# A graph layer with h in two scaled fp16 parts in place of three bf16 parts

**Trace summary.** One profiled execution on the slowest core, in us unless ns is written; L12 is line 12 of the kernel. 1 busy time (PEld: TensorE's weight loads), 2 busy tenths in 40 slices (PEclk: granted clock), 3 DMA queues, 4 the chain that ended last, 5 costly groups with the idle time before them and its releaser, 6 DMA issues.

```text
span 519.1 us, 28271 instructions
## 1 busy us (share of the span) xinstructions
PE 462.3 (89%) x12541; PEld 406.7 (78%) x12541; DVE 435.6 (84%) x536; ACT 385.4 (74%) x525; POOL 330.1 (64%) x226
## 2 busy tenths in 40 slices
PE   1014799899999999999999999999999999999994
PEld 1003689788888888888888888888898888888884
DVE  4789998977988898898898889889888988969550
ACT  2679778677787788787878778878787877877720
POOL 5587995655596677668668766866966875215100
PEclk9999999999999999999999999999999999999998
DMA  9677038744645555555564565556555456554300
GB/s 204 193 210 201 11 110 219 200 125 123 185 123 151 158 140 137 148 168 139 130 180 131 145 156 154 142 131 180 131 151 156 137 141 157 144 144 112 98 3 10
DMA packets 142767, 73.70 MB, mean 142 GB/s; under 512 B 26780, under 2 KB 140686, under 8 KB 142518
## 3 DMA queue, kind: packets, MB, share of 16 engines
q1 hardware_dynamic: 139241, 65.32, 47.1%
q0 software_dynamic: 3168, 4.90, 4.0%
q10 hardware_dynamic: 234, 1.65, 0.8%
HBM read 66.98 MB, written 4.86 MB: 138 GB/s over the span
## 4 chain that ended last, share of the span: by engine, by line
PE 88%; DVE 5%; DMA 2%; ACT 2%; issue 2%; POOL 0%; SPq 0%; DVEq 0%
PE sum_ps L889 27%; PE sum_ps L911 21%; PE count_ps L876 18%; PE sum_ps L897 14%; PE sum_ps L926 3%; PE sum_ps L933 3%; ACT h_sb L381 2%; PE sum_ps L861 1%; DMA g<-in_dst,row_i 1%; DMA dst_sb<-in_dst 1%; DVE counts L638 1%; DVE var L614 1%; DVE counts L675 1%; DVE h_parts L679 1%; DVE hi_hot L713 1%
## 5 line engine op out<-in xcount | busy, mean ns | idle before, releaser
L433 ACT CAST counts<-count_ps 128x882 bf16<-128x882 f32 (+2 forms) x369 | 327.1, 973 | 58.4 <-PE count_ps L876 56.7
L713 DVE TENSOR_TENSOR lo_hot<-lo_table,codes 128x3328 bf16<-128x3328 bf16 (+3 forms) x123 | 232.6, 1891 | 44.7 <-PE count_ps L876 41.6
L540 POOL DMA_INDIRECT ell<-comb_rows,ell_idx x50 | 123.5, 2470 | 99.1 <-DVE ell_idx L685 70.4
L889 PE MATMUL sum_ps<-counts,h_parts 128*128 128x256 bf16 (+1 forms) x1225 | 145.6, 273 | 0.0
L876 PE MATMUL count_ps<-hi_hot,lo_hot 64*128 64x49 bf16 x6256 | 115.2, 183 | 22.0 <-DVE hi_hot L713 11.4
L876 PEld LDWEIGHTS count_ps<-hi_hot,lo_hot 64*128 64x128 bf16 x6256 | 98.0, 94 | 44.8 <-issue 29.0
L889 PEld LDWEIGHTS sum_ps<-counts,h_parts 128*128 128x128 bf16 x1225 | 114.4, 99 | 18.5 <-issue 0.3
L911 PE MATMUL sum_ps<-e_hot,edges 128*64 128x24 f32 x3528 | 112.3, 217 | 0.2 <-issue 0.2
L911 PEld LDWEIGHTS sum_ps<-e_hot,edges 128*64 128x64 f32 x3528 | 107.0, 138 | 3.0 <-issue 0.4
L520 POOL DMA_INDIRECT g<-in_dst,row_i x49 | 89.1, 1818 | 21.2 <-issue 11.1
L713 DVE TENSOR_TENSOR hi_hot<-hi_table,codes 128x1300 bf16<-128x1300 bf16 (+3 forms) x123 | 102.6, 834 | 0.0
(11 more groups left out here) (111 smaller groups left out, 200.8 us busy)
## 6 DMA issues: line engine op xcount, KB each, us to landing
edges<-in_edge_attr SPq DMA_DIRECT2D x294, 192.0 KB
h_rows<-h_sb SPq DMA_DIRECT2D x1, 1568.0 KB, 10.2
x_sb<-in_x SPq DMA_DIRECT2D x4, 384.0 KB, 10.0
out<-o_sb SPq DMA_DIRECT2D x24, 64.0 KB
comb_rows<-counts ACTq DMA_DIRECT2D x1, 1443.8 KB
dst_rows<-in_dst SPq DMA_DIRECT2D x49, 18.0 KB
ell<-comb_rows,ell_idx POOLq DMA_INDIRECT x50
g<-in_dst,row_i POOLq DMA_INDIRECT x49
```

The costliest lines, as they stand in the source:

```text
L433: nc.scalar.copy(counts[j % 2][:, :, 0:2 * half].rearrange("p s (h i) -> p h s i", h=2)[:, :, :, first + a:first + b], count_ps[u % 3][:, ...
L540: nc.gpsimd.indirect_dma_start(out=ell[j % 2][0:rows, h, :, :].rearrange("p s w -> p (s w)"), out_offset=None, in_=comb_dram[:, :], in_off ...
L713: return nc.vector.tensor_tensor(out_ap.rearrange("p i (a t) -> p i a t", t=2), bc(table_ap.rearrange("p (o a t) -> p o a t", o=1, t=2), [ ...
L889: nc.tensor.matmul(sum_ps[m % 2][:, 0:cols], parts[:, s, 0:2 * F], counts[m % 2][:, s, 0:cols], start=(s == 0), stop=False, skip_group_che ...
```

**Starting point.**

- median of 3 runs: 515.69 us (514.45 to 516.74)
- profiled execution, own time: 520.9 us
- its span: 519.1 us
- PE (TensorE matmul) busy: 462.3 us, 89%
- PEld (weight load, overlaps PE) busy: 406.7 us, 78%
- DVE (VectorE) busy: 435.6 us, 84%
- ACT (ScalarE) busy: 385.4 us, 74%
- POOL (GpSimd) busy: 330.1 us, 64%
- mean granted TensorE clock: 0.996 of full speed

**Task.**

```python
# x: 6250 x 64; src, dst: 206250 edges, sorted by dst; edge: 206250 x 64
h = jnp.maximum(_layernorm(x, axis=-1), 0.0)
msg = h[src] + edge
agg = jax.ops.segment_sum(msg, dst, num_segments=6250)
out = x + jax.nn.relu(agg @ W1 + b1) @ W2 + b2
```

**Modification.** h is multiplied by 8192 and split into two fp16 parts: the first is the rounded value, written by ScalarE, the second is what remains, written by VectorE in one instruction that waits for the first. The counts are copied out of PSUM as fp16 and divided by 8192 on the way, so that the copy becomes an activation with a scale. The third part, its products and the instructions that made it are gone, and the 49 products of a turn are spread anew over rounds 0, 2 and 4.

```diff
+    H_SCALE = 8192.0
...
-        h_parts = sb("h_parts", [P, NT, 3, F], bf16)
-        counts = [sb(f"counts{b}", [P, NT, 2 * P], bf16) for b in range(2)]
-        arena = [counts[b][:, :, :].rearrange("p s q -> p (s q)") for b in range(2)]
+        h_parts = sb("h_parts", [P, NT, 2, F], f16)
+        counts = [sb(f"counts{b}", [P, NT, 2 * P], f16) for b in range(2)]
+        arena = [counts[b][:, :, :].rearrange("p s q -> p (s q)").bitcast(bf16) for b in range(2)]
...
-                def take_part(part):
-                    if part == 0:
-                        act.wait_ge(h_made, SLICES - ACT_SLICES)
-                        act.wait_ge(h_scaled, ACT_SLICES)
-                        nc.scalar.copy(h_parts[:, :, 0, :], tops(h_sb)).then_inc(part_made, 1)
-                    else:
-                        act.wait_ge(rest_made, 1)
-                        nc.scalar.copy(h_parts[:, :, 1, :], tops(rest_sb)).then_inc(part_made, 1)
+                def take_part():
+                    act.wait_ge(h_made, SLICES - ACT_SLICES)
+                    act.wait_ge(h_scaled, ACT_SLICES)
+                    nc.scalar.activation(h_parts[:, :, 0, :], h_sb[:, :, :], ACT.Copy, scale=H_SCALE).then_inc(part_made, 1)
...
-                    nc.scalar.copy(
+                    nc.scalar.activation(
                         counts[j % 2][:, :, 0:2 * half].rearrange("p s (h i) -> p h s i", h=2)[:, :, :, first + a:first + b],
-                        count_ps[u % 3][:, :, 0:(b - a) * NT].rearrange("p h (i s) -> p h s i", s=NT)).then_inc(copied, 1)
+                        count_ps[u % 3][:, :, 0:(b - a) * NT].rearrange("p h (i s) -> p h s i", s=NT),
+                        ACT.Copy, scale=1.0 / H_SCALE).then_inc(copied, 1)
...
-                    if j == 1:
-                        act.wait_ge(rest_in_parts, 1)
...
                         if j == 0 and u == 2:
-                            take_part(0)
-                        if j == 0 and u == 5:
-                            take_part(1)
+                            take_part()
...
                 def rest_of_h():
-                    dve.wait_ge(h_made, SLICES - ACT_SLICES)
-                    dve.wait_ge(h_scaled, ACT_SLICES)
-                    nc.vector.tensor_tensor(rest_sb, h_sb[:, :, :], tops(h_sb), ALU.subtract).then_inc(rest_made, 1)
-
-                def rest_of_rest():
-                    dve.wait_ge(rest_made, 1)
-                    nc.vector.tensor_tensor(h_parts[:, :, 2, :], rest_sb, tops(rest_sb), ALU.subtract
-                                            ).then_inc(rest_in_parts, 1)
+                    dve.wait_ge(part_made, 1)
+                    nc.vector.scalar_tensor_tensor(out=h_parts[:, :, 1, :], in0=h_sb[:, :, :], scalar=H_SCALE,
+                                                   in1=h_parts[:, :, 0, :], op0=ALU.mult, op1=ALU.subtract
+                                                   ).then_inc(rest_in_parts, 1)
...
-                        if j == 0 and b == 1:
+                        if j == 0 and b == 2:
                             rest_of_h()
-                        if j == 0 and b == 3:
-                            rest_of_rest()
...
-                def high_sums(m, his):
+                def node_sums(m, his):
                     cols = sum_cols(m)
+                    last = None
                     for s in his:
-                        nc.tensor.matmul(sum_ps[m % 2][:, 0:cols], parts[:, s, 0:2 * F],
-                                         counts[m % 2][:, s, 0:cols], start=(s == 0), stop=False,
-                                         skip_group_check=True)
-
-                def low_sums(m, his):
-                    cols = sum_cols(m)
-                    for s in his:
-                        half = slice(s % 2 * F, s % 2 * F + F)
-                        last = nc.tensor.matmul(sum_ps[m % 2][half, 0:cols], parts[:, s, 2 * F:3 * F],
-                                                counts[m % 2][:, s, 0:cols], start=False, stop=False,
+                        last = nc.tensor.matmul(sum_ps[m % 2][:, 0:cols], parts[:, s, :],
+                                                counts[m % 2][:, s, 0:cols], start=(s == 0), stop=False,
                                                 skip_group_check=True)
                     return last
...
-                HIGH = [0, 20, 20, 40, 40, 49]
-                LOW = [0, 0, 5, 5, 17, 49]
-                assert HIGH[-1] == NT and LOW[-1] == NT
+                NODES = [0, 17, 17, 33, 33, 49]
+                assert NODES[-1] == NT
...
-                            high_sums(m, range(HIGH[v], HIGH[v + 1]))
+                            last = node_sums(m, range(NODES[v], NODES[v + 1]))
                             if v % 2 == 1 and v // 2 < tiles_in(m):
                                 edge_sums(m, v // 2, range(TILES_E))
-                            if LOW[v] < LOW[v + 1]:
-                                last = low_sums(m, range(LOW[v], LOW[v + 1]))
```

**Outcome.** Faster: a run takes 7.4% less time than it did.

The kernel after takes 478.9 us (median) against 516.22 us before on the same chip, a ratio of 0.9257 (95% interval 0.9197 to 0.9318). Ratios leave out executions in a slower state, here one of the four of the kernel after, at 485.8 us. The forecast was 475 us in a range from 464 to 488.

A forecast was written before the change was run, and what follows sets the result against it. TensorE was taken to bound the kernel; turns falling from 18.44 to 16.8 us save 39 us over some 24 turns, the start 2 us, so 515.7 less 41 is 475 us, with a range from 464 to 488.

The forecast's parts named there:

- 64-column products: TensorE's products of the third part of h: removing them takes away 15.5% of the 18.44 us turn, 2.86 us.
- VectorE binds next: After the change VectorE's unchanged 16.5 us of work a turn sets the pace, against about 15.6 us for TensorE.
- The scaled copies: ScalarE's fifteen count copies a turn become scaled activations; at an estimated 0.07 us more each, ScalarE needs 15.9 us.
- the forecast's way to a slower kernel: Each scaled copy costs 0.3 us more than the cast, ScalarE needs 19.3 us, kernel about 536 us; chance of slower 0.03.
- The mean turn: Three engines within a microsecond wait for one another a little: 16.8 us a turn, 1.64 us saved on some 24 turns.
- The start: At the start VectorE's one 3.3 us pass over h in the chain gives way to a later one; 2 us should show.

**Why the time was forecast within its range, and which steps were wrong.**

**The gain is the 64-column products.** The forecast said that TensorE bounds the kernel before, that the products of the third part of h, with 64 columns, take 2.86 us of an 18.44 us turn, and that they are nearly all of the gain. That held. With these products put back on weights of zeros, in the rounds where they had been, and all else left as changed, the kernel took 515.56 us, 0.9987 (0.995 to 1.0025) of the time before; without them it takes 478.9. Its turn was 18.25 us, and with every wait of TensorE taken away a turn took 15.60: the products are worth 2.65 us, near the 2.86 read from the trace.

**"VectorE binds next" was half right.** The forecast gave VectorE 16.5 us of work a turn and TensorE 15.6, so that VectorE alone would set the pace. Two limits turned out to lie within 0.2 us of each other. One is VectorE: a round of its program, read from one write of `rp_f` to the next (it writes this tile once a turn), took 16.2 us in the kernel after, with no idle time (64.90 us for four rounds, busy in 64.76). The other is TensorE, and here the forecast left a wait out: to its 15.5 us come 0.5 us in which it waits for ScalarE to empty a PSUM buffer, because ScalarE has put two small copies ahead of it in that round. With VectorE's busy time cut from 16.0 to 14.8 us a turn the regular turn stayed at 16.04 us. With four products moved into the round ahead of this wait the wait was gone and the quickest turns took 15.60 us, but VectorE's own round still took some 16.3 us. With both, the turn was 15.60 us again and again.

**The scaled copies were mis-sized.** The forecast added 0.07 us to each of ScalarE's fifteen count copies, 1 us a turn, for the scale. In 200 to 300 us the copy of 882 columns took 1.03 us as a scaled activation and 1.02 as a cast, and ScalarE's busy time a turn went from 14.69 to 14.60 us. With that falls the forecast's way to a slower kernel (536 us), which needed 0.3 us more for each. The page ScalarE: Activation LUTs of the Trainium skill (the section on what ACT_TABLE_LOAD costs) gives for an ACTIVATE with immediate scale and bias 186 ns and 0.833 ns for an element, an estimate of 0.92 us here; the trace has 1.03, and this decides.

**The mean turn came out right for another reason.** The forecast was 16.8 us, as VectorE's 16.5 and a little waiting of three engines for each other. The mean was 16.85 us, but made of regular turns of 16.04 us and some long ones, up to 22.70, so that its agreement with 16.8 is in part luck. Over 21 turns the part above 16.04 is 17 us, 10.7 of it in two turns. The forecast did not name GpSimd, and it is what the long turns hang on. With its additions of b2 left out, 1.25 us a turn, no turn took over 16.91 us and the kernel 462.5 us. With VectorE's one-hot writes for the edges cut short in its place, the long turns went too, but for one of 18.1 us near the start (463.3 us). The chain in the longest turn reads: one indirect gather holds GpSimd for 9.58 us, VectorE waits 3.77 us for the next one's data, TensorE stands still for 2.88 us, and then its clock is at 0.50 (1.2 GHz) for about 10 us. Of the 6.66 us that this turn is over 16.04, the stand is 2.88, one tile's 36 edge products at the low clock are 1.75 (4.04 in place of 2.29), and sixteen products of h are 1.67 (3.59 in place of 1.92); the rest is mostly in the count steps.

**What slows GpSimd is a compare of VectorE that is under way.** An instruction of GpSimd on 1x2 numbers took 0.22 us in 19 of 21 turns before and 0.94 us or more in 19 of 21 after. In the kernel after, each of these 19 began while a VectorE compare with both inputs in SBUF was under way and ended 0.08 us after it; the two of 0.22 us began while VectorE stood idle. One began 0.19 us into a compare of 1.88 us and took 1.77 us. It is the moment that counts and not VectorE's load: with VectorE's edge one-hots cut short the instruction took 0.22 us in 19 of 21 turns, but with four products moved as well it took 1.36 us or more in 15 of 21. The page SBUF — State Buffer of the Trainium skill ("Who interferes with whom") states that a VectorE instruction with two inputs in SBUF contends with a GpSimd instruction that reads SBUF, and ("SBUF: two separate sides") that whichever starts first holds the shared ports to its end; the trace agrees in these instructions. VectorE pays too: in each regular turn of before one compare took 2.14 us in place of 1.88 and one edge one-hot 1.25 in place of 1.04, both begun while a GpSimd instruction was under way.

The long gathers carry the same mark. From 60 us on the kernel after has 44 of the gathers of `ell`: two took 0.94 us, and of the other 42 all but one ended 0.78 to 0.86 us after the end of a two-input instruction of VectorE (such ends come about once in a microsecond). During the one of 9.58 us such instructions followed each other without a gap until 141.89 us, 8.76 us after its start; then came a reduction with one input, and the gather ended 0.82 us after 141.89. In the kernel before no gather took over 3.09 us from 75 us on, and VectorE paused some 2 us a turn; where VectorE's edge one-hots were cut short none took over 4.8 us. This is read from traces and was not isolated: what was not tried is a VectorE compare that leaves those ports alone. Nor is it shown why some gathers ended between two compares and others did not.

**The start was, if anything, over-sized.** The forecast gave 2 us for the pass over h that leaves the chain. The first finished sums are copied 3.7 us earlier (76.61 to 72.92 us), but that stretch holds a turn's products too: with the changed start and the products put back they are copied at 75.22 us. So 1.4 us came with the start and the fp16 parts and 2.3 with the products, in one profiled execution of each.

**What to carry to other kernels.**

When work is taken from the engine that bounds a kernel, look next at the waits that its idle time will open, by round and not by share: the next limits here were VectorE's 16.2 us and one PSUM buffer emptied 0.5 us late behind two small copies, and behind both an engine nobody counted, GpSimd, which waits out VectorE's compares. To learn what an engine needs for a turn, measure along its own program from one instruction to the same one a turn later, in a stretch where it has no idle time. The busy time of VectorE and GpSimd here held their waiting for each other: VectorE's round was 16.45 us busy before, 16.2 us after, and 16.0 us with GpSimd's additions of b2 left out. And an idle stretch of TensorE can be paid again in its clock: a turn with less TensorE work can be longer than one with more.

**What the runs showed of the hardware that was not expected.**

- With 2.1 us less TensorE work a turn than the kernel after the granted clock averaged 0.90 in place of 0.98, and the kernel took 494.1 us in place of 478.9. Waits of 1.08, 0.51 and 0.63 us close together were followed by a stretch at 0.50. The page TensorE: Matmul & The Clock Gate of the Trainium skill ("HAM oscillation") tells of the same thing in a loop whose matmuls wait for DMAs in every round; in this run the waits were for PSUM buffers, and the trace agrees that the clock falls anew in each turn. Not every stand costs clock: with four products moved, TensorE stood for 2.09 us at 377 us and kept its full clock.
- Moving four of 49 products by one round, with no work added, shortened the quickest turns to 15.60 us and still made the kernel slower, 0.9397 (0.9359 to 0.9435) of the time before against 0.9257 (0.9197 to 0.9318), with four turns of 22.5 to 23.8 us in its profiled execution in place of the kernel after's one of 22.7 and one of 20.1.
- The same indirect gather of GpSimd took from 0.94 to 9.58 us in one execution.
